# Moving one slice of a gate product from VectorE to GpSimd for four tiles of a fused conditioned FFN

### Which function is being tuned?

```python
def mx_linear(x, w):
    return jnp.einsum('bsh,oh->bso', mx_qdq(x), mx_qdq(w))
g = mx_linear(x, w_gate)          # w_gate: 1376 x 512
u = mx_linear(x, w_up)            # w_up:   1376 x 512
return mx_linear(jax.nn.silu(g) * u, w_down)    # w_down: 512 x 1376
...
x = x + _L0_ffn_ref(_L0_cond_ref(x, cond_128, ...), w_gate, w_up, w_down)
```

### What does the change do?

For tiles 0 to 3 the gate product of the third slice (352 columns) is no longer made by VectorE. ScalarE copies the up slice from PSUM to an SBUF tile, `up_copy`, after the three SiLUs, and GpSimd multiplies from that copy. In GpSimd's program the product of tile t stands ahead of the scaling of tile t, so behind the scaling of the unit before it. VectorE takes the maxima of the first two slices (1024 columns) and of the third (352 columns) by two instructions, the second of which waits for GpSimd's product. TensorE may reuse the third slice's up bank once the copy is made. The other 28 tiles are as before.

```diff
+def on_pool(t, s):
+    return t < 4 and s == 2
+
+def mul_count(t, s):
+    return sum(not on_pool(i, r) for i in range(t + 1) for r in range(3) if (i, r) <= (t, s))
+
 def max_count(p):
-    return sum(2 if with_c(i) else 1 for i in range(p + 1))
+    return sum((2 if with_c(i) else 1) + (is_tile(i) and on_pool(UNITS[i][1], 2)) for i in range(p + 1))
...
+        up_copy = sb("up_copy", [P, SLICES[2]], f32)
...
             for p in range(LASTP + 1):
+                if is_tile(p) and on_pool(UNITS[p][1], 2):
+                    n = UNITS[p][1]
+                    pool.wait_ge(up_copied, n + 1)
+                    pool.tensor_tensor(hidden(n, 2), hidden(n, 2), up_copy[:, :], ALU.mult).then_inc(pool_mul_r, 1)
                 pool.wait_ge(inv_r, p + 1)
...
                     silu(t, 2)
+                    if on_pool(t, 2):
+                        if t:
+                            act.wait_ge(pool_mul_r, t)
+                        act.activation(up_copy[:, :], U[2][:, 0:SLICES[2]], ACT.Copy).then_inc(up_copied, 1)
                 widen(p - 2)
...
                     else:
-                        dve.wait_ge(mul_r, 3 * (n + 1))
+                        if on_pool(n, 2) and g1 == span(p)[1]:
+                            dve.wait_ge(pool_mul_r, n + 1)
+                        dve.wait_ge(mul_r, mul_count(n, 2))
...
                     gate(t, 1)
-                    gate(t, 2)
-                    maxima(p, XG, span(p)[1])
+                    if on_pool(t, 2):
+                        maxima(p, XG, XG + OFF[2] // GROUP)
+                        maxima(p, XG + OFF[2] // GROUP, span(p)[1])
+                    else:
+                        gate(t, 2)
+                        maxima(p, XG, span(p)[1])
...
             def gate_up(j, s):
-                if j:
-                    pe.wait_ge(mul_r, 3 * (j - 1) + s + 1)
+                if j and on_pool(j - 1, s):
+                    pe.wait_ge(up_copied, j)
+                elif j:
+                    pe.wait_ge(mul_r, mul_count(j - 1, s))
...
                 if j in MIX_AFTER:
-                    pe.wait_ge(mul_r, 3 * (j + 1))
+                    pe.wait_ge(mul_r, mul_count(j, 2))
+                    if on_pool(j, 2):
+                        pe.wait_ge(up_copied, j + 1)
                     mix(MIX_AFTER[j])
```

More of the change, by code:

```diff
@@ L229, in adaln_mx_ffn @@
         gu_r, silu_r, mul_r = sem("gu_r"), sem("silu_r"), sem("mul_r")
+        up_copied, pool_mul_r = sem("up_copied"), sem("pool_mul_r")
         y_r, sum_r = sem("y_r"), sem("sum_r")
@@ L859, in down @@
                 if j >= TILES - 4:
-                    pe.wait_ge(mul_r, 3 * TILES)
+                    pe.wait_ge(mul_r, mul_count(TILES - 1, 2))
                 for c in range(FC):
```

### What did one profiled run look like?

The page is one execution under the profiler, slowest core; times in us unless marked ns, Lnnn a source line. Parts: engine busy times, 40 slices in busy tenths (PEclk is TensorE's granted clock), DMA queues, the critical chain, the costliest instruction groups (busy, mean ns, idle before and its releaser), DMA issues.

```text
span 302.5 us, 4285 instructions
## 1 busy us (share of the span) xinstructions
PE 254.7 (84%) x1444; PEld 122.3 (40%) x1444; DVE 253.1 (84%) x291; ACT 207.8 (69%) x343; POOL 151.8 (50%) x105
## 2 busy tenths in 40 slices
PE   3452133988599999999999999999999999999965
PEld 2350022334244444444444345434443444444422
DVE  5999898999978878887888788878887888889861
ACT  2789999665776677668766866696668666666520
POOL 1734442336445664666466646664666466633410
PEclk9995555699999999999999999999999999999999
DMA  7999998498599679986996699765999677562374
GB/s 243 351 228 275 251 213 196 97 323 155 98 204 230 114 113 220 238 125 136 201 254 117 128 186 238 148 119 112 246 123 216 113 136 157 100 134 67 91 189 155
DMA packets 90543, 53.24 MB, mean 176 GB/s; under 512 B 77432, under 2 KB 77946, under 8 KB 90426
## 3 DMA queue, kind: packets, MB, share of 16 engines
q1 hardware_dynamic: 86484, 46.48, 66.1%
q0 software_dynamic: 3456, 6.29, 15.6%
q10 hardware_dynamic: 582, 0.20, 0.3%
HBM read 25.57 MB, written 14.68 MB: 133 GB/s over the span
## 4 chain that ended last, share of the span: by engine, by line
PE 53%; DVE 10%; ACT 7%; issue 5%; DMA 3%; POOLq 1%; ACTq 0%; DVEq 0%
PE G L846 18%; PE U L846 18%; PE Y L863 9%; PE CP L863 6%; DVE am L666 5%; ACT CX L521 4%; DVE S L706 3%; DMA QT<-q 3%; ACT S L541 1%; DVE q L695 1%; PE G L863 1%; ACT ex L465 1%; PE U L863 1%; ACT sc L475 1%; ACT yo L533 1%
## 5 line engine op out<-in xcount | busy, mean ns | idle before, releaser
L846 PE MATMUL G<-wT,QT 128*128 128x512 bf16 x336 | 118.7, 357 | 2.6 <-ACT CX L521 2.0
L846 PE MATMUL U<-wT,QT 128*128 128x512 bf16 x336 | 118.3, 357 | 0.0
L285 POOL TENSOR_TENSOR S<-S,inv 128x1376 f32<-128x1376 f32 (+2 forms) x34 | 83.8, 2466 | 20.8 <-DVE q L680 14.1
L706 DVE TENSOR_TENSOR S<-S,U 128x512 f32<-128x512 f32 (+1 forms) x96 | 60.2, 631 | 32.2 <-ACT S L541 32.2
L541 ACT ACTIVATE S<-G 128x512 f32<-128x512 f32 (+1 forms) x96 | 52.3, 551 | 44.7 <-PE U L846 44.7
L285 POOL TENSOR_TENSOR S<-CX,inv 128x512 f32<-128x512 f32 x28 | 29.1, 1041 | 86.0 <-DVE q L680 76.7
L496 ACT ACTIVATE q<-q 128x1888 bf16<-128x1888 fp8e4 (+2 forms) x40 | 68.0, 1699 | 4.2 <-DVE q L680 4.0
L666 DVE TENSOR_REDUCE am<-S 128x43 f32<-128x1376 f32 (+1 forms) x34 | 55.3, 1627 | 1.1
L695 DVE TENSOR_TENSOR q<-q,sc 128x1888 bf16<-128x1888 bf16 (+4 forms) x43 | 49.4, 1149 | 2.4 <-ACT q L496 2.0
L846 PEld LDWEIGHTS G<-wT,QT 128*128 128x128 bf16 x336 | 32.8, 98 | 44.0 <-issue 7.8
L846 PEld LDWEIGHTS U<-wT,QT 128*128 128x128 bf16 x336 | 32.8, 98 | 32.0
(11 more groups left out here) (104 smaller groups left out, 223.6 us busy)
## 6 DMA issues: line engine op xcount, KB each, us to landing
X<-in_x_dram SPq DMA_DIRECT2D x32, 256.0 KB, 5.4
out_dram<-yo POOLq DMA_DIRECT2D x24, 256.0 KB, 4.2
stage<-in_L_ffn_w_down_dram SPq DMA_DIRECT2D x4, 688.0 KB, 5.8
yo<-in_x_dram SPq DMA_DIRECT2D x8, 256.0 KB, 3.1
out_dram<-yo SPq DMA_DIRECT2D x8, 256.0 KB, 2.0
stage<-in_L_ffn_w_gate_dram SPq DMA_DIRECT2D x3, 512.0 KB, 5.0
stage<-in_L_ffn_w_up_dram SPq DMA_DIRECT2D x3, 512.0 KB, 6.1
S<-in_L_ffn_w_gate_dram SPq DMA_DIRECT2D x1, 512.0 KB, 8.5
```

Source lines behind the costliest of these rows:

```text
L285: return eng.tensor_tensor(groups(scaled(p, g0, g1)), groups(values(p, g0, g1)), inv[:, p % 2, g0:g1].unsqueeze(2).broadcast_to([P, g1 - g ...
L706: dve.tensor_tensor(hidden(t, s), hidden(t, s), U[s][:, 0:SLICES[s]], ALU.mult).then_inc(mul_r, 1)
L846: last = pe.matmul(bank[:, 0:w], xk, wT[:, m * DC + k, OFF[s]:OFF[s] + w], start=(k == 0), stop=(k == DC - 1))
```

### How fast was the old version?

| what | value |
|---|---|
| median of 3 runs | 306.93 us (305.98 to 307.82) |
| the profiled execution: its own time, its span | 304.32 us, 302.5 us |
| TensorE (PE) busy | 254.7 us, 84% |
| VectorE (DVE) busy | 253.1 us, 84% |
| ScalarE (ACT) busy | 207.8 us, 69% |
| GpSimd (POOL) busy | 151.8 us, 50% |
| 40 to 80 us: busy PE, DVE, ACT, POOL | 25.60, 38.32, 30.12, 17.22 of 40 us |
| 90 to 100 us: busy PE, DVE, ACT, POOL | 10.00, 8.83, 6.57, 5.91 of 10 us |
| 140 to 280 us: busy PE, DVE, ACT, POOL | 138.51, 117.31, 98.84, 78.77 of 140 us |

### What happened to the run time?

Run time went up by 1.3%.

The changed kernel took 310.22 us (median of 4 runs, 307.95 to 311.83) against 306.46 us before: the ratio is 1.0128, with an interval of 1.0068 to 1.0188, so slower by about 1.3%. The prediction was 309.8 us, slower by 0.9%.

The account below looks back on a forecast made before the run. VectorE was taken to bound the kernel while tiles 0 to 3 are gated. Three tiles losing 1.1 us each (3.3), less tile 0's 0.4, put tile 3's maxima 2.9 us later: 309.8 us, 0.9% slower, range 308.3 to 311.3.

Parts of the forecast that it names:

- Tile 0's gain of 0.4 us: VectorE at tile 0: GpSimd is free before it, so the product is in time and the tile saves 0.4 us.
- 1.1 us lost per tile: Loop of tiles 1 to 3: 7.0 us against 5.94, so 1.1 us more for each of three tiles, 3.3.
- one round of the loop: Tiles 1 to 3: rounding's end, 0.13, scaling 3.5, product 0.7, handover 0.1, maxima 0.45, 2.1 to next rounding's end: 7.0 us.
- 2.9 forecast: Lag at tile 3's maxima: 3.3 us from three tiles, less tile 0's 0.4, gives 2.9 us later.
- The smaller terms: In the loop of tiles 1 to 3: handover after GpSimd's product 0.1 us, then VectorE's third-slice maxima 0.45 us.
- ScalarE's four copies: Copies of the third up slice for tiles 0 to 3, claimed to fall into ScalarE's idle time.
- The rival: TensorE's stream recovers the lag in small gaps, 1.5 us of 140 to 280 us; time 307.0 us; within 0.5%: chance 0.12.
- the product's place in GpSimd's program: Tiles 1 to 3: the product stands behind GpSimd's scaling, busy until 75.05, while VectorE waits from about 74.3.

### Why was the prediction right?

The kernel became slower, by 1.28% (0.68 to 1.88), where 0.9% was forecast.

**The main cause.** VectorE, GpSimd and VectorE again form a loop while tiles 1 to 3 are gated: VectorE rounds a tile, GpSimd scales the next (3.5 us) and then makes the third slice's product (0.93 us), VectorE takes that slice's maxima, scales back and rounds again. Before the change GpSimd was done with its scaling at 75.05 us and VectorE came to its scaling back at 75.15, 0.10 us later. After the change the same two times are 76.17 and 77.52, 1.35 us apart, as the product and the third slice's maxima (0.43 us until VectorE's next row starts) now stand between them. The difference, 1.25 us, is what each round of the loop grew by: the roundings, 5.94 us apart, came 7.19 us apart, and VectorE idled 1.52 us per tile. From tile 0's first gate to ScalarE's eviction of a mixed tile that releases TensorE's stream it took 26.68 us against 23.32, 3.36 more. With the product made twice the same stretch took 29.88 us, VectorE's waits grew by 0.89 us each, and the kernel took 314.6 us.

**Tile 0's gain of 0.4 us.** The prediction let tile 0 gain, since nothing stands before its product. Right. GpSimd was free for it, and VectorE went from the first gate to the next scaling back in 3.46 us against 3.84. With the change for tile 0 alone the stretch was 0.37 us shorter. That kernel still took 1.0048 of the time before (1.002 to 1.0076), with losses outside the stretch that stay open; so the gain is shown in the trace, not in the time.

**1.1 us lost per tile.** The prediction added up one round of the loop to 7.0 us. The mechanism was right and one term was mis-sized: the product, put at 0.7 us by its share of columns in GpSimd's 512-column scaling (1.05 us), took 0.93. Per tile the loss was 1.25 us, and three times 1.25 less 0.38 is 3.37 us, against 2.9 forecast. The smaller terms nearly cancel (the handover took 0.04 us instead of 0.1, the third slice's maxima 0.52 instead of 0.45). GpSimd's two scaling rows give (2.51 - 1.05) / 864 columns = 1.69 ns a column and 0.185 us fixed; the product, if its fixed part is the same, comes to 2.1 ns a column. The Trainium skill, GPSIMD Engine Reference, section 3.1 Elementwise, gives about 2.6 cycles an element for an addition of two tensors, and section 1 Specifications a clock of 1.2 GHz; by these two figures an estimate is 2.2 ns a column. The trace agrees for the product. The scaling, whose second input is one value repeated over 32 columns, is faster than that, at 1.69 ns.

**The copies cost nothing.** The prediction put ScalarE's four copies into its idle time. Right. With the copies and the split maxima alone, and VectorE making all products, the kernel took 0.9999 of the time before (0.9961 to 1.0038).

**TensorE does not recover the lag.** The rival was that TensorE's stream makes up for it in its small gaps. The prediction was right to give it a small chance: the 3.6 us by which the evictions ahead of its stream are late are still there, as 3.9 us, 156 us later.

**What the prediction did not see.** It named the product's place in GpSimd's program as the reason for the loss, and in the changed kernel the wait behind the scaling is the whole loss: there no scaling back was held (0.86 and 1.13 us, as before). But another place does not turn the loss into a gain. With the product moved ahead of the scaling's long part VectorE's wait vanished, yet the kernel took 307.4 us, still 1.0059 of before (1.0018 to 1.0101), and the stretch was 1.32 us longer than before. GpSimd's scaling then ended later, and VectorE's scaling back, which reads two SBUF tiles, stood still until it had ended: its row grew from 1.13 to 2.15 us. An idle 352-column product in the kernel before held each scaling back by 0.65 us, though no other engine waited for it, while memsets of 0.82 us at the same place held nothing. So of the 3.36 us the other place took away 2.04; what was left is two holds (2.8 us) less what VectorE saves on four tiles (1.5 us, the split maxima counted). No run tried a place that avoids both the wait and the holds.

### What carries over to other kernels?

Before moving work to an engine that is idle half of the time, follow one round of the loop that it stands in and look at how early it is ready for what comes next there; here GpSimd was at 50% busy over the whole span, and was done 0.1 us before VectorE's next step. For work moved to GpSimd count also the VectorE operations with two SBUF inputs that will meet it: they are held even when no semaphore joins the two. A hold of that kind is not listed as a wait; it shows as a busy row longer than others of its shape.

### What did the runs show of the hardware?

- VectorE's scaling back, with two SBUF inputs, did not proceed while a GpSimd product or scaling that had started before it ran: it took 1.77 us instead of 1.13 beside a product of 0.93 us, 2.15 us beside a scaling of 2.50 us, and 1.13 us beside 0.82 us of memsets. The Trainium skill, SBUF — State Buffer, section Who interferes with whom, says that such an instruction contends with a GpSimd instruction that reads SBUF and not with one that only writes it; these runs agree with both halves. VectorE's gate product, with one input in PSUM, and its maxima, with one input, kept their 0.68 and 1.22 us beside GpSimd's scaling.
- TensorE's clock near the stream's start and end differs between traces. After the change it was granted 0.74 of full speed on average from 80 to 84 us and stood at 0.50, the lower of its two levels (1.2 and 2.4 GHz), from 82 to 85 us; it fell during the mixing that began at 81.55 behind 3.56 us of idle time. In the kernel before it stayed at 1.00 behind 2.74 us of idle time, but with the copies and the split alone it was 0.64 on average from 80 to 84 us, behind 2.80 us. At the end the same eleven matmuls took 2.55 us in one trace and 3.64 us in the other. A difference of a microsecond between single executions is not to be put down to the code.
